# Graph attention and expert routing on one core: the roles of the mask and of g in the attention product are exchanged

### Which function is being tuned?

```python
def gnn(x, adj, W_gcn, W_att, a_att):        # x: 4096 x 128, normalised rows; adj: 4096 x 4096 int32
    logx = logmap0(x)
    Wx = logx[:, 1:] @ W_gcn
    h_in = logmap0(proj(expmap0(concat([0, Wx]))))
    h = h_in @ W_att
    e = h @ a_att[:128] + (h @ a_att[128:]).T
    att = softmax(where(adj > 0, e, -9e15), axis=1)
    emb = proj(elu(att @ h))
    return expmap0(sigmoid(logmap0(emb)))
x = x + gnn(layernorm(x), adj, ...)
x = x + moe(layernorm(x))                     # 8 experts 128 -> 512 -> 128, the best 2 of a token, gelu
```

### What was edited?

g becomes the stationary operand, in two float32r parts of 128 columns, and the mask, now float32r, moves 512 columns at a time, four tiles of rows beside each other. The products stay in the features of x (128 columns, the first of them replaced by the weight), and the linear map to h is applied to the 512 sums of a batch afterwards, by four matmuls that also turn them back to rows. The adjacency is read in pieces of 1 MB, 2 KB runs, through four buffers into eight mask pieces; the eight masks of batch 0 are made among the vector steps of the prologue. The products that sum x over all rows move from ahead of the attention to behind batch 0.

```diff
+NP = 8; PJ = NT // NP; QW = GB * P; PW = PJ * QW; RAWS = 4; PIECES = NB * NP; AHEAD = NP + RAWS
+PARTS = 2; PART = F32R
...
-            for t in range(3):
-                sp.dma_start(raw[:, t, :], adjT[t]).then_inc(s_adj[t], 16)
+            def batch_rows(b, q):
+                return adjT[bass.ds(GB * b, GB), :, PJ * P * q:PJ * P * (q + 1)].rearrange("k p n -> p k n")
+            for n in range(RAWS):
+                sp.dma_start(piece(n), batch_rows(0, n)).then_inc(s_adj[n], 16)
...
+            for n in range(RAWS, AHEAD):
+                sp.wait_ge(s_mask, n - RAWS + 1)
+                sp.dma_start(piece(n % RAWS), batch_rows(n // NP, n % NP)).then_inc(s_adj[n % RAWS], 16)
...
-            def attend(b, k, first=False):
-                n = GB * b + k
-                pe.wait_ge(s_mask, n + 1)
-                if not first:
-                    pe.wait_ge(s_pf, n - GB + 1)
-                for j in range(NT):
-                    if first and k == 0 and j % CH == 0:
-                        pe.wait_ge(s_g3, j // CH + 1)
-                    m = mmul(ps[k][:, 0:3 * G], mask[:, k, j * P:(j + 1) * P],
-                             g[:, j, :, :].rearrange("p a b -> p (a b)"), start=(j == 0), stop=(j == NT - 1))
-                m.then_inc(s_at, 1)
+            def attend_piece(b, q, par, parts=range(PARTS), wait_sums=True):
+                pe.wait_ge(s_mask, NP * b + q + 1)
+                if q == 0 and wait_sums:
+                    pe.wait_ge(s_ev, b - 1)
+                edges = mask[:, q, :].rearrange("p (k a i) -> p a k i", k=GB, a=PJ)
+                for a in range(PJ):
+                    for k in parts:
+                        m = mmul(ps[par][:], g[:, k, PJ * q + a, :], edges[:, a],
+                                 start=(q == 0 and a == 0 and k == 0), stop=(q == NP - 1 and a == PJ - 1 and k == PARTS - 1))
+                if PARTS - 1 in parts:
+                    m.then_inc(s_at, 1)
+            def attend_first():
+                for k in range(PARTS):
+                    for q in range(NP):
+                        if q % 2 == 0:
+                            pe.wait_ge(s_gp[k], q // 2 + 1)
+                        attend_piece(0, q, 0, (k,), False)
+            def rows_of_sums(b, par):
+                pe.wait_ge(s_ev, b + 1)
+                if not (isinstance(b, int) and b < 1):
+                    pe.wait_ge(s_pf, b)
+                for k in range(GB):
+                    m = mmul(ps[2 + k // 2][:, k % 2 * G:k % 2 * G + G], oT[:, par, k * P:(k + 1) * P], wpost[:],
+                             start=True, stop=True)
+                m.then_inc(s_po, 1)
...
+            attend_first()
+            sum_x()
             spread_u()
...
+            def evict(b, par):
+                act.wait_ge(s_at, NP * b + NP)
+                act.activation(oT[:, par, :], ps[par][:], ACT.Copy).then_inc(s_ev, 1)
...
+            def make_mask(b, q, first=False):
+                v.wait_ge(s_adj[q % RAWS], 16 * (NP // RAWS) * b + 16 * (q // RAWS + 1))
+                if not first:
+                    v.wait_ge(s_at, NP * b + (q - NP + 1))
+                TS(mask[:, q, :], raw[:, q % RAWS, :], 0, None, ALU.is_gt).then_inc(s_mask, 1)
...
-                v.reduce_sum(tk[:, k, :], ps[k][:, 0:3 * G].rearrange("p (a g) -> p g a", g=G), AX_X).then_inc(s_pf, 1)
+                v.tensor_copy(tk[:, 0:2, :].rearrange("p k g -> p (k g)"), ps[2][:, 0:2 * G]).then_inc(s_tk, 1)
+                v.tensor_copy(tk[:, 2:4, :].rearrange("p k g -> p (k g)"), ps[3][:, 0:2 * G]).then_inc(s_pf, 1)
...
+                for t in range(NT):
+                    TS(gf[:, t, :], x[:, t, :], vec[:, 24, t:t + 1], vec[:, 10, t:t + 1], ALU.mult, ALU.add).then_inc(s_gt, 1)
...
+                TT(g[:, 1, cs, :], gf[:, cs, :], g[:, 0, cs, :], ALU.subtract).then_inc(s_gp[1], 1)
...
-            take(0, 0)
+            v.wait_ge(s_u, 1)
+            v.tensor_copy(ty[0:1, 1, :], ps[5][0:1, 0:D]).then_inc(s_ub, 1)
```

More of the change, by code:

```diff
@@ L8 @@
 F32 = mybir.dt.float32
+F32R = mybir.dt.float32r
 BF16 = mybir.dt.bfloat16
@@ L41 @@
 FCH = 4
-PARTS = sorted(((p, c) for p in range(3) for c in range(4)), key=lambda pc: (pc[0] + pc[1], pc[0]))
-CASTS = [pc for pc in PARTS if pc[0] < 2]
+NP = 8
+PJ = NT // NP
+QW = GB * P
+PW = PJ * QW
+RAWS = 4
+PIECES = NB * NP
+AHEAD = NP + RAWS
+ZERO_PIECES = NB - 1
+PARTS = 2
+PART = F32R
 class Steps:
@@ new lines, in gnn_moe_kernel, with at @@
+        XS = SCR + 16640
+        base = (nc.sbuf_base + 31) // 32 * 32
+        arena = sb("arena", [P, (XS + NT * D * 4) // 4])
+        def at(name, shape, dt, offset):
+            return nc.alloc_sbuf_tensor_at(name, shape, dt, offset=base + offset)
+        x = at("x", [P, NT, D], F32, XS)
+        raw = at("raw", [P, RAWS, PW], I32, RAW)
+        mask = at("mask", [P, NP, PW], PART, MASK)
+        g = at("g", [P, PARTS, NT, D], PART, GS)
+        xT = at("xT", [P, N], F32, GS)[:]
+        gf = at("gf", [P, NT, D], F32, SCR)
@@ new lines, in gnn_moe_kernel @@
+        xrow = at("xrow", [P, 2, GB, TOP, ROW], F32, SCR)
+        te = at("te", [P, 2, GB, D], F32, SCR + 8320)
+        x1 = at("x1", [P, 2, GB, D], F32, SCR + 12416)
+        w1 = at("w1", [P, E * H], F32, RAW)[:]
+        w2 = at("w2", [P, E * H], F32, RAW + 16384)[:]
+        xs = at("xs", [P, 8, ROW], F32, MASK)[:]
+        xsT = at("xsT", [P, 4, P], F32, MASK + 4160)[:]
+        w1c = at("w1c", [P, 4, H], F32, MASK + 6208)[:]
+        w2c = at("w2c", [P, 4, H], F32, MASK + 14400)[:]
+        hT = at("hT", [P, 4, H], F32, MASK + 22592)[:]
@@ new lines, in gnn_moe_kernel @@
+        b2c = at("b2c", [P, 8, D], F32, MASK + 30784)[:]
+        b1c = at("b1c", [P, 4, HK], F32, MASK + 34880)[:]
+        ya = at("ya", [P, 2, D], F32, MASK + 34944)[:]
+        ys = at("ys", [P, 4, D], F32, MASK + 35968)[:]
+        yplane = [at(f"yplane{k}", [P, NT, D], F32, (MASK, MASK + 38016)[k])[:] for k in range(TOP)]
+        wide_adj = at("wide_adj", [P, NT, P], I32, RAW)[:].rearrange("p j i -> p (j i)")
+        sc_row = at("sc_row", [P, N], F32, RAW + 16384)[:]
+        ex_row = at("ex_row", [P, N], F32, MASK)[:]
@@ L91, in gnn_moe_kernel @@
+        grp = at("grp", [P, 5, P], F32, MASK + 16384)
+        onesf, part_max, diag, row_max, h_sum = (grp[:, i, :] for i in range(5))
+        gres = at("gres", [P, NT, D], F32, MASK + 32768)[:]
+        unitz = at("unitz", [P, PW], I32, RAW)[:]
+        unitd = at("unitd", [P, PJ, QW], I32, RAW + 8192)
+        unitds = unitd[:].rearrange("p a i -> p (a i)")
         b1t = sb("b1t", [P, E * HK])
         b2b = sb("b2b", [P, E * D])
-        raw = sb("raw", [P, 4, N], I32)
-        mask = sb("mask", [P, GB, N], BF16)
@@ L95, in gnn_moe_kernel @@
-        maskf = mask[:].rearrange("p a n -> p (a n)").bitcast(F32)
-        xT = maskf[:, 0:N]
-        rawf = raw[:].bitcast(F32).rearrange("p a n -> p (a n)")
+        spare = sb("spare", [P, SPARE, ROW])[:]
+        wgT = sb("wgT", [P, P])
+        waq = sb("waq", [P, G])
+        waT = sb("waT", [P, DC])
+        a2 = sb("a2", [P, 1])
+        vraw = sb("vraw", [P, 256])
+        wpost = sb("wpost", [P, G])
+        oT = sb("oT", [P, 2, QW])
         ident = sb("ident", [P, P])
@@ L179, in gnn_moe_kernel @@
         s_xT = [sem(f"xT_in{c}") for c in range(4)]
-        s_adj = [sem(f"adj_in{i}") for i in range(4)]
+        s_adj = [sem(f"adj_in{i}") for i in range(RAWS)]
         s_gw = sem("gate_weights_in")
@@ L214, in gnn_moe_kernel @@
         s_wu = sem("wide_identity")
-        s_wk = sem("wide_first_mask")
+        s_wk = sem("wide_first_masks")
         s_wuo = sem("wide_identity_out")
[L217 to L220, removed]
+        s_ww = [sem(f"wide_window_in{k}") for k in range(RAWS)]
+        s_gt = sem("g_tiles")
+        s_gf = sem("g_full")
+        s_gr = sem("g_rest")
+        s_gp = [sem(f"g_part{k}") for k in range(PARTS)]
         s_mask = sem("mask_ready")
-        s_at = sem("attention_done")
+        s_at = sem("pieces_done")
+        s_ev = sem("sums_evicted")
+        s_po = sem("sums_turned")
         s_pf = sem("attention_taken")
@@ L314, in _ @@
             with sp.If(wide > 0):
[L316 to L319, removed]
+                for k in range(RAWS):
+                    sp.wait_ge(s_adj[k], 16 * (AHEAD // RAWS))
+                with sp.Fori(0, NT) as t:
+                    src = adjT[bass.ds(t, 1)].rearrange("a p n -> (a p) n")
                     sp.wait_ge(s_wr, t)
-                    sp.dma_start(raw[:, 0, :], adjT[bass.ds(t, 1)].rearrange("a p n -> (a p) n")).then_inc(s_wa, 16)
+                    sp.dma_start(wide_adj, src).then_inc(s_wa, 16)
@@ L323, in _ @@
                 sp.wait_ge(s_wu, 1)
[L324 to L329, removed]
@@ L330, in _ @@
-                sp.wait_ge(s_wk, 1)
-                stream(window)
-            with sp.Else():
-                stream(lambda t: adjT[bass.ds(t, 1)].rearrange("a p n -> (a p) n"))
-            sp.wait_ge(s_mask, NT - 1)
```

(191 more changed lines are left out.)

147 lines of the change are left out of this document (59 added, 88 removed).

### What does the profiler show before the change?

The page is one execution under the profiler, slowest core; times in us unless marked ns, Lnnn a source line. Parts: engine busy times, 40 slices in busy tenths (PEclk is TensorE's granted clock), DMA queues, the critical chain, the costliest instruction groups (busy, mean ns, idle before and its releaser), DMA issues.

```text
span 477.1 us, 10488 instructions
## 1 busy us (share of the span) xinstructions
PE 362.9 (76%) x2597; PEld 278.5 (58%) x2597; DVE 315.1 (66%) x1190; ACT 270.5 (57%) x994; POOL 180.1 (38%) x242
## 2 busy tenths in 40 slices
PE   1961899999999898799963032099999999999600
PEld 0740555555666565466632031099999999999600
DVE  0596993867798885898847357436666667666344
ACT  1152600736776674777755951077888787888600
POOL 5000000000008173434615617426767676666700
PEclk9975799999999999899987555589999999999955
DMA  3997459999999899697343102222222222222199
GB/s 102 344 430 295 178 204 431 365 407 352 363 358 363 373 366 387 232 398 310 125 177 126 40 11 73 68 58 70 69 67 69 65 77 67 72 68 71 41 244 289
DMA packets 36031, 97.81 MB, mean 205 GB/s; under 512 B 5410, under 2 KB 28192, under 8 KB 31648
## 3 DMA queue, kind: packets, MB, share of 16 engines
q1 hardware_dynamic: 31504, 87.93, 50.8%
q0 software_dynamic: 4496, 9.52, 5.6%
HBM read 85.29 MB, written 12.14 MB: 204 GB/s over the span
## 4 chain that ended last, share of the span: by engine, by line
issue 46%; PE 29%; POOL 18%; SPq 3%; DMA 3%; DVE 0%; POOLq 0%
POOL disp L424 16%; PE ps L579 14%; PE ps L588 13%; SPq L370 2%; PE ps L570 2%; DMA raw<-planes 1%; DMA disp<-xrow,slot 0%; DMA planes<-raw,yid 0%; DMA raw<-disp 0%; POOL still L415 0%; POOLq L75 0%; POOL mask L386 0%; SPq L352 0%; POOL pad L387 0%; DVE x L1382 0%
## 5 line engine op out<-in xcount | busy, mean ns | idle before, releaser
L504 PE MATMUL ps<-gb,mask 128*128 128x387 bf16 x1024 | 176.5, 332 | 11.4 <-DVE mask L962 11.4
L504 PEld LDWEIGHTS ps<-gb,mask 128*128 128x128 bf16 x1024 | 100.6, 99 | 82.0 <-DVE mask L962 12.0
L415 POOL TENSOR_TENSOR still<-nhalf 128x1 f32<-128x1 f32 x80 | 21.8, 272 | 239.4 <-DVE slot L1196 196.5
L424 POOL DMA_INDIRECT disp<-xrow,slot x64 | 78.4, 1225 | 18.3 <-issue 18.0
L805 ACT ACTIVATE raw<-ps,raw 128x128 f32<-128x128 f32 x288 | 81.9, 373 | 1.9 <-PE ps L579 1.8
L432 POOL DMA_INDIRECT planes<-raw,yid x72 | 73.8, 1025 | 13.2 <-issue 10.8
L579 PE MATMUL ps<-raw 128*128 128x128 f32 x576 | 78.4, 280 | 0.0
L962 DVE TENSOR_SCALAR mask<-raw 128x2048 bf16<-128x2048 int32 x64 | 76.5, 1221 | 1.1 <-issue 0.7
L588 PE MATMUL ps<-hb,raw 128*128 128x128 f32 x576 | 75.8, 275 | 0.0
L579 PEld LDWEIGHTS ps<-raw 128*128 128x128 f32 x576 | 71.5, 195 | 0.8 <-issue 0.3
L588 PEld LDWEIGHTS ps<-hb,raw 128*128 128x128 f32 x576 | 69.9, 192 | 0.0
(11 more groups left out here) (213 smaller groups left out, 450.5 us busy)
## 6 DMA issues: line engine op xcount, KB each, us to landing
raw<-in_adjT SPq DMA_DIRECT2D x32, 2048.0 KB, 9.8
raw<-disp SPq DMA_DIRECT2D x72, 65.0 KB, 1.9
raw<-in_w SPq DMA_DIRECT2D x2, 2048.0 KB, 8.4
raw<-planes SPq DMA_DIRECT2D x16, 256.0 KB, 5.4
x<-in_x_rows SPq DMA_DIRECT2D x4, 512.0 KB, 10.9
mask<-in_xT SPq DMA_DIRECT2D x4, 512.0 KB, 11.6
out<-x SPq DMA_DIRECT2D x8, 256.0 KB, 4.5
planes<-raw,yid POOLq DMA_INDIRECT x72
```

What stands on the lines that cost most here:

```text
L415: pool.tensor_tensor(out=still[:, i:i + 1], in0=nhalf[:], in1=nhalf[:], op=ALU.add).then_inc(done, 1)
L424: pool.indirect_dma_start(disp, bass.IndirectOffsetOnAxis(slot[:, par, i:i + 1], axis=0), xrow[:, par, k, c, :], None).then_inc(s_sc[par], 16)
L504: m = mmul(ps[k][:, 0:3 * G], mask[:, k, j * P:(j + 1) * P], g[:, j, :, :].rearrange("p a b -> p (a b)"), start=(j == 0), stop=(j == NT - 1))
```

### How fast was the old version?

| | |
|---|---|
| time, median of 3 runs | 480.91 us (480.41 to 481.57) |
| span of the profiled execution | 477.1 us |
| PE busy in the span | 362.9 us (76%) |
| DVE busy | 315.1 us (66%) |
| ACT busy | 270.5 us (57%) |
| POOL busy | 180.1 us (38%) |
| HBM read | 85.29 MB |
| first and last attention matmul begin | 58.6 us, 252.6 us |

### Did it help?

Slower: a run takes 1.6% more time than it did.

The changed kernel takes 486.86 us (486.22 to 487.62, 4 runs) against 480.66 us in the runs beside it: the ratio is 1.0155, 95% interval 1.0097 to 1.0213, slower. The profiled execution has a span of 485.4 us, 8.3 us more than before; the medians differ by 6.2 us. Each kernel has one profiled execution, so differences of a microsecond between two of them can be chance.

A forecast was written before the change was run, and what follows sets the result against it. The prediction took TensorE's matmuls to bound the kernel up to batch 3 and the ring of scatters from the first dispatch on; savings of 1.1 x 4 + 2 + 2.5 = 9 us gave 472 us, range 456 to 492.

The forecast's parts named there:

- the first dispatch: Start of the first scatter, ahead of the ring: expected 0 to 4 us earlier, entered in the sum as 2 us.
- The matmul itself: TensorE's batches: 64 matmuls of 512 float32r columns at the bfloat16 column rate, 0.234 us each, 15 us a batch.
- the side that the prediction feared: Matmuls or masks: float32r at half rate, or its masks written at half speed; 31 us more, 512 us; slower overall 0.27.
- The ring of scatters: From the first dispatch on, scatters and normalisation set a 25.6 us period; about 1.1 us less each, 4 to 5 over four.
- Behind the last mask: End of the run: 8 matmuls, an eviction and a turn replace 32 matmuls, saving 2 to 3 us.
- The rate of reading: Transfers in 2 KB runs: at 439 or 425 GB/s, 8.39 MB take 19 to 20 us, below the ring.

### Why was the prediction wrong?

The forecast was 472 us, 9 us less than the kernel before; the kernel got 6 us slower, 486.86 us, with a ratio of 1.0155 (1.0097 to 1.0213).

**The main cause.** The change put the 32 products that sum x over all rows behind the attention of batch 0, and in VectorE's program the copies of what follows from them stand ahead of the first mask of batch 1. TensorE sat idle for 18.05 us before batch 0 and did these products after it, from 77.41 us, in 7.15 us; VectorE waited 18.92 us and the transfers stood still from 60 us to about 88. TensorE's own order stopped batch 1 too, since these products and the two that follow stand ahead of it. With these products alone put back ahead of the attention, where TensorE has nothing else to do, the kernel took 474.92 us, a ratio of 0.9939 (0.9899 to 0.9980) to the kernel before, and the first scatter of routed rows began at 144.07 us instead of 153.68. With four masks of batch 1 made before the wait as well, it took 471.67 us, a ratio of 0.9855 (0.9780 to 0.9930). With the four masks alone, and the sums left behind batch 0, it took 480.71 us, a ratio of 1.0038 (1.0002 to 1.0073). So where the sums stand is worth some 10 us at the first scatter (9.6 without the early masks, 10.4 with them), and the early masks about 4 (3.7 and 4.5).

**The step that failed** is "I expect the first dispatch 0 to 4 us earlier". The prediction named the wait, VectorE for the sums and reading with 12 pieces in, and then did not price it. It came 10.1 us later: the first scatter began at 153.68 us instead of 143.59. In the kernel before, the last of the vectors behind the sums was copied at 70.48 us, because these products ran ahead of the attention and the two that follow stood between the tiles of batch 0. After the change it was copied at 86.33 us. The sums of batch 0 were all taken at 93.32 us instead of 81.43, 11.9 us later, although its matmuls had ended at 77.5 us, some 3 us earlier than before. From there to the first scatter the changed kernel needed 60.4 us instead of 62.2: of the 11.9 us lost, 1.8 came back. (Some of the loss lies ahead of batch 0, which began at 60.99 us instead of 58.61, when g was ready; no run changed that.) TensorE's timeline of the kernel before held what was needed: its 64 records of these sums run from 46.7 to 58.7 us, ahead of batch 0, in time in which g was being made.

**A smaller part of the same step** is the clock. Behind the idle time batch 0 ran at a granted clock of 0.87 on the mean, between the levels of 1.2 and 2.4 GHz, and took 16.49 us; with the sums put back ahead of it, and begun 1.7 us behind their end, it ran at 1.00 and took 14.80. The sums in the gap cost nothing there and gave 1.7 us back.

**The matmul itself** was sized right. The forecast was 0.234 us for 512 float32r columns, from the bfloat16 rate. With the sums put back ahead, at a clock of 1.00, the 64 matmuls of batch 0 took 14.80 us, 0.231 us each. The Trainium skill, page "TensorE: Matmul & The Clock Gate", section "Back-to-back issue gap", gives columns / 2.4 GHz + 2.5 ns for an isolated matmul at the full clock, which would be an estimate of 0.216 us, and about 0.131 us for 512 columns in a sustained stream of weight loads and matmuls. The trace, in which each of these matmuls has its weight load, comes out 7% above the first and far above the second. The mask in float32r cost 1.228 us, as the bfloat16 one (1.230). So the side that the prediction feared, half rate in either, did not happen: the kernel was slower for another reason.

**The ring of scatters**, in which a batch's scatter releases the normalisation that leads to the next one, was found right, and its gain was mis-sized: 4 to 5 us were forecast over four periods, and 0.6 were seen. The four periods took 103.6 us (153.68 to 257.29) in the changed kernel and 104.3 (143.59 to 247.85) in the kernel before; from the first scatter to the end of the last the two need 162.3 and 162.5 us. VectorE's timeline of the changed kernel, from 163 to 181 us and from 193 to 206 us, in two of these periods, shows where it went:

```profile
173.85 0.18 DVE L1205 RECIPROCAL bv<-bv 128x4 f32<-128x4 f32 x1
174.51 0.16 DVE L1209 TENSOR_TENSOR bv<-bv 128x4 f32<-128x4 f32 x1 [0.49 <-DVE bv L1205]
...
179.00 0.17 DVE L1257 CAST slot<-slotf 128x8 uint32<-128x8 f32 x1 [0.21 <-DVE slotf L1252]
...
198.39 0.18 DVE L1205 RECIPROCAL bv<-bv 128x4 f32<-128x4 f32 x1
200.47 0.16 DVE L1209 TENSOR_TENSOR bv<-bv 128x4 f32<-128x4 f32 x1 [1.91 <-DMA disp<-xrow,slot]
...
204.98 0.17 DVE L1257 CAST slot<-slotf 128x8 uint32<-128x8 f32 x1
```

Line 1209 is the normalisation that needs the scatter's buffer, line 1257 places the next scatter. The way between them is 4.5 us, where the kernel before took 5.3 (162.23 to 167.55 us): the saved sums are there. But in the first period VectorE came to line 1209 only 8.1 us after the last scatter was issued (166.43), and not held up by it; its own program of a whole batch was the limit, and there the gain was waited away. In the next it came in time and waited 1.91 us for the scatter. The two limits take turns, so a shorter way behind the scatter need not shorten the period. This is read from the trace; no run tried it, and it is not the whole account: in the five other kernels run here, whose ring has the same instructions as the changed one's, the four periods took 99.8 to 102.8 us, the least with the sums alone put back, which is about the gain that was forecast. From the first scatter to the end of the last those five need 158.5 to 161.5 us. What makes the periods differ is not explained.

**Behind the last mask** 2 to 3 us were forecast, and none came. From the end of the last mask to the last rows taken from PSUM the changed kernel needs 7.6 us (255.98 to 263.59) and the kernel before 7.5 (246.07 to 253.57). The last 16 matmuls, begun after 5.72 us of waiting for a mask, took 5.97 us at a granted clock of 0.63, so 0.37 us each instead of 0.23.

**The rate of reading** was assumed from stretches with 4 KB and 16 KB runs, 425 to 439 GB/s. Runs of 2 KB gave 383 to 387 GB/s with the engines full, and runs of 8 KB 426. With pieces of the same size read in 8 KB runs (they hold other entries of the adjacency, so that kernel works out another graph's output) the kernel took 483.44 us, a ratio of 1.0112 (1.0034 to 1.0190) to the kernel before, which overlaps the changed kernel's. From the last copy of the vectors behind the sums to the first scatter it gained 1.0 us, so the rate is not what made the kernel slower. The Trainium skill, page "DMA: Bandwidth & Descriptors", section "Specifications", gives 512 bytes as the least transfer for the line rate. For these loads the measured rates disagree: at 2 KB they are 9% below those at 8 KB.

### What carries over to other kernels?

When a product is moved to make room at the head of an engine's program, ask who waits for its result and what stands behind that wait in the waiting engine's own order: here 7.15 us of matmuls, out of place, held up VectorE, the masks, the buffers and the transfers at once, and cost some 10 us at the first scatter. Work that fits into a gap should stay in the gap even where its result is needed late; here it also left the granted clock at 1.00 instead of 0.87 for the matmuls that followed. A gain is to be priced at the point that the rest of the run hangs on, here the first scatter, by when each engine can begin and not by how much less it has to do.

### What did the runs show of the hardware?

- A float32r matmul with 512 moving columns took 0.231 us at the full granted clock, about the bfloat16 rate per column (0.177 us for 387); VectorE wrote a float32r mask of 128 x 2048 as fast as a bfloat16 one, 1.228 against 1.230 us.
- Loads whose runs in HBM are 2 KB, 16 KB apart, moved 383 to 387 GB/s with the DMA engines full (100 to 130 us of the changed kernel); runs of 8 KB moved 426 (108 to 120 us of the kernel that reads so).
